# A graph-attention loop with two groups in its body, rings of two and one group of look-ahead

### What is the reference?

```python
h = (x_flat @ W_gat).reshape(M, HEADS, NUM_EXPERTS)
a_src = (h * att_src).sum(-1)
a_dst = (h * att_dst).sum(-1)
e = jax.nn.leaky_relu(a_src[src] + a_dst[dst], negative_slope=0.2)
e_max = jax.ops.segment_max(e, dst, num_segments=M)
ee = jnp.exp(e - e_max[dst])
denom = jax.ops.segment_sum(ee, dst, num_segments=M)
alpha = ee / (denom[dst] + 1e-16)
msg = h[src] * alpha[:, :, None]
agg = jax.ops.segment_sum(msg, dst, num_segments=M).reshape(M, HEADS * NUM_EXPERTS) + b_gat
```

### What was edited?

The body of the loop holds two groups in place of four and runs twice as often, the rings have two buffers, and the look-ahead is one group. TensorE multiplies the picks of group g+1 ahead of the placed product of group g. The wait of the picks for the read of the picks before them is dropped, and VectorE waits for the placed product of the group before ahead of its new masks.

```diff
--- before.py
+++ after.py
@@ -201,8 +201,8 @@
     SORTS = 2
     SC = EC // SORTS
     SLOTS = 8
-    DEPTH = 4
-    LEAD = 2
+    DEPTH = 2
+    LEAD = 1
     EP = EC + (LEAD + DEPTH) * SLOTS
     LOW, HIGH = 64, TP // 64
     COUNTED = 256
@@ -439,7 +439,7 @@
             chain.step(nc.vector.tensor_copy(eights[:, 0:1], count[:, 0:1]))
             chain.step(nc.vector.tensor_scalar(count[:, 0:1], count[:, 0:1], float(SORTS), None, ALU.mult))
             chain.step(nc.vector.tensor_scalar(trips[:], count[:, 0:1], float(DEPTH - 1), None, ALU.add))
-            chain.step(nc.vector.tensor_scalar(trips[:], trips[:], 2, None, ALU.arith_shift_right))
+            chain.step(nc.vector.tensor_scalar(trips[:], trips[:], 1, None, ALU.arith_shift_right))
             n_eights = dve.value_load(eights[0:1, 0:1], min_val=1, max_val=SC // 8)
             sections = [key[:, c * SC:(c + 1) * SC] for c in range(SORTS)]
             with dve.Fori(0, n_eights) as i:
@@ -878,7 +878,7 @@
         local2 = lambda name, shape, dt=F32: sb(name, shape, dt, inner)
         mark2 = lambda name: sem(name, inner)
         ring = lambda name, n, shape, dt=F32: [local2("%s%d" % (name, q), shape, dt) for q in range(n)]
-        idx = ring("idx", DEPTH, [P, SLOTS], U32)
+        idx = ring("idx", 2, [P, SLOTS], U32)
         got = ring("got", DEPTH, [P, SLOTS, FIELDS])
         is_lo = ring("is_lo", DEPTH, [P, SLOTS, P])
         is_hi = ring("is_hi", DEPTH, [P, SLOTS, TILES])
@@ -920,7 +920,7 @@
                         if j == SLOTS - 3:
                             pool.wait_ge(got_free, g1 + 1)
                             pool.sem_inc(pool_passed, 1)
-                            nc.gpsimd.tensor_copy(idx[(q + 1) % DEPTH][:],
+                            nc.gpsimd.tensor_copy(idx[(q + 1) % 2][:],
                                                   edge_src[:, ds(i * (DEPTH * SLOTS) + SLOTS * (q + 1), SLOTS)]).then_inc(idx_ready, 1)
 
         @block.tensor
@@ -956,6 +956,8 @@
                     pe.wait_ge(hot_ready, g1 + LEAD)
                     pe.wait_ge(turned_copied, g1 + (LEAD - 1))
                     turn(q + LEAD)
+                    pe.wait_ge(turned_copied, g1 + LEAD)
+                    pick(q + LEAD)
                     for j in range(SLOTS):
                         if j % HALF_SLOTS == 0:
                             pe.wait_ge(placed_ready, i * (2 * DEPTH) + (2 * q + 1 + j // HALF_SLOTS))
@@ -965,9 +967,6 @@
                                 placed[q % 2][:, j, k * HALF:(k + 1) * HALF, :].rearrange("p t f -> p (t f)"),
                                 start=False, stop=False)
                     mm.then_inc(summed, 1)
-                    pe.wait_ge(turned_copied, g1 + LEAD)
-                    pe.wait_ge(picks_read, g1)
-                    pick(q + LEAD)
             for k in range(2):
                 nc.tensor.matmul(bank(4 + k)[:, 0:260], zeros[:, 0:P], zeros[:], start=False, stop=True)
 
@@ -1031,7 +1030,7 @@
                     step(nc.vector.scalar_tensor_tensor(logit[:], logit[:], 0.2, logit[:], ALU.mult, ALU.max), 3)
                     nc.vector.tensor_tensor(logit[:, 0], logit[:, 0], logit[:, 1], ALU.subtract).then_inc(exp_wanted, 1)
 
-                    dve.wait_ge(summed, g1 + 2)
+                    dve.wait_ge(summed, g1 + LEAD)
                     masks(q + LEAD, i * (DEPTH * SLOTS) + SLOTS * (q + LEAD))
                     dve.wait_ge(exp_given, g1)
                     weight4 = message[q % 2][:, :, 16:20].rearrange("p j (h a) -> p j h a", a=1).broadcast_to([P, SLOTS, HEADS, 4])
```

### What did one profiled run look like?

How to read it: one execution, slowest core, us unless ns; L and a number is a source line. 1 busy time by engine, 2 the same in 40 slices (tenths; PEclk the granted TensorE clock), 3 DMA queues, 4 the chain that set the end, 5 groups by cost and what they waited for, 6 DMA issues and landing times. The chain is left out here.

```text
span 1224.5 us, 18990 instructions
## 1 busy us (share of the span) xinstructions
PE 915.3 (75%) x7093; PEld 656.0 (54%) x7093; DVE 804.0 (66%) x1589; ACT 364.9 (30%) x603; POOL 224.3 (18%) x200
## 2 busy tenths in 40 slices
PE   0996489846988982945659947395986799977996
PEld 0996448845777771233446416363776455542332
DVE  7999934336888876749962997725233588734556
ACT  3443032111101113420023010314552556654551
POOL 2000050007777740000000917001000000000000
PEclk9998695567999996986658988567555789977998
DMA  9850006000001110000000000000000000000001
GB/s 212 155 98 14 1 10 153 18 9 9 8 8 8 8 5 0 1 1 0 1 1 1 0 0 1 1 1 1 1 0 0 1 2 2 2 0 1 2 1 28
DMA packets 39661, 23.30 MB, mean 19 GB/s; under 512 B 21670, under 2 KB 38054, under 8 KB 39334
## 3 DMA queue, kind: packets, MB, share of 16 engines
q1 hardware_dynamic: 35494, 21.00, 8.4%
q0 software_dynamic: 4096, 1.32, 1.7%
HBM read 21.20 MB, written 1.10 MB: 18 GB/s over the span
## 5 line engine op out<-in xcount | busy, mean ns | idle before, releaser
L917 POOL DMA_INDIRECT got<-node_table,idx x128 | 128.9, 1007 | 37.4 <-issue 34.0
L963 PE MATMUL psum<-placed,is_lo 128*128 128x260 f32 x512 | 120.8, 396 | 16.5 <-DVE placed L1045 16.5
L963 PEld LDWEIGHTS psum<-placed,is_lo 128*128 128x128 f32 x512 | 99.2, 196 | 35.3 <-DVE placed L1045 20.0
L326 PE MATMUL psum<-hi_masks,lo_masks 128*128 128x128 fp8e4 x1024 | 59.6, 222 | 27.9 <-DVE hi_masks L410 27.4
L1045 DVE TENSOR_TENSOR placed<-is_hi,psum 128x2080 f32<-128x2080 f32 x32 | 72.8, 2318 | 2.5 <-DVE psum L1038 2.2
L326 PEld LDWEIGHTS psum<-hi_masks,lo_masks 128*128 128x128 fp8e4 x1024 | 58.7, 99 | 29.3 <-DVE hi_masks L410 27.8
L1310 ACT ACTIVATE e_hidden<-psum,w_f3b 128x832 f32<-128x832 f32 x64 | 57.8, 950 | 47.8 <-PE psum L1253 47.8
L1253 PE MATMUL psum<-x_stacked,padded 64*128 64x416 f32 x256 | 58.9, 582 | 4.1 <-ACT e_hidden L1310 2.2
L314 PE MATMUL psum<-by_col,w_tok 64*64 64x204 f32 x800 | 37.3, 342 | 31.3 <-ACT by_col L365 30.8
L1840 DVE COPY mine<-w_f2w 128x129 f32 x128 | 25.2, 241 | 53.6 <-ACT h L1885 36.2
L548 PE MATMUL psum<-ident,tok 128*64 128x128 f32 x130 | 23.6, 366 | 47.6 <-DVE tok L521 47.6
(11 more groups left out here) (485 smaller groups left out, 2013.5 us busy)
## 6 DMA issues: line engine op xcount, KB each, us to landing
rows<-in_x SPq DMA_DIRECT2D x48, 224.0 KB, 6.6
got<-node_table,idx POOLq DMA_INDIRECT x128, 2.5
padded<-in_L_ffn_W SPq DMA_DIRECT2D x17, 64.0 KB, 2.3
e_dst<-in_L_ffn_edge_index SPq DMA_DIRECT2D x1, 1024.0 KB, 4.9
e_src<-in_L_ffn_edge_index SPq DMA_DIRECT2D x1, 1024.0 KB, 7.5
w_tok<-in_L_tok_weight SPq DMA_DIRECT2D x2, 400.0 KB, 8.8
w_f1wd<-in_L_ffn_Wd SPq DMA_DIRECT2D x2, 256.0 KB, 4.0
w_f3w<-in_L_ffn_W SPq DMA_DIRECT2D x8, 64.0 KB, 2.2
```

Source lines behind the costliest of these rows:

```text
L326: mm = nc.tensor.matmul(bank(4)[:, 0:P], lo[:, P * j:P * (j + 1)], hi[:, :, 8 * j:8 * j + 8], start=(c == 0 and j == 0), stop=(c == COUNTI ...
L917: nc.gpsimd.indirect_dma_start(got[q][:, j, :], None, table, bass.IndirectOffsetOnAxis(ap=idx[q][:, j:j + 1], axis=0)).then_inc(gathered[q ...
L963: mm = nc.tensor.matmul(bank(4 + k)[:, 0:260], is_lo[q][:, j, :], placed[q % 2][:, j, k * HALF:(k + 1) * HALF, :].rearrange("p t f -> p (t ...
```

### How fast was the old version?

| what | value |
|---|---|
| median of 3 runs | 1223.01 us (1220.78 to 1224.36) |
| profiled execution, its own time | 1226.31 us |
| its span | 1224.5 us |
| granted TensorE clock, mean of the span | 0.804 |
| busy, PE / VectorE / ScalarE / GpSimd | 915.3 / 804.0 / 364.9 / 224.3 us |
| indirect gathers (L917) | x128, 128.9 us busy |
| placed products (L963) | x512, 120.8 us busy |
| spreading of the message (L1045) | x32, 72.8 us busy, mean 2318 ns |

### Did it help?

The edit cost 3.5% of the run time.

The changed kernel took 1263.49 us (median of 4 runs, 1263.09 to 1274.26) beside 1223.68 us before (1220.78 to 1225.22): a ratio of 1.0354, 95% interval 1.0319 to 1.039.

A forecast was written before the change was run, and what follows sets the result against it. The prediction took a serial ring of masks, turn, copy, picks and product, 12.5 us a group, to bound the graph loop. 28 us over 15 groups, -1.3 and +4 made about 31 more: 1254 us, between 1244 and 1274.

The forecast's parts named there:

- 16 groups paced by the gathers at 10.63 us: Graph loop before the change: GpSimd's gathers set the pace, a group every 10.63 us, VectorE and TensorE close behind.
- the count: Graph loop: the number of groups stays 16, the body running eight times in place of four.
- The ring: Graph loop: masks, turn, product, copy idle and picks in series, 12.5 us a group, 28 us more over 15.
- The first groups at the lower clock: Start of the graph loop: first groups, still at the lower clock, are now on the ring, +4 us.
- The sum: Graph loop: 28 us over 15 groups, -1.3 for the last picks, +4 for the first groups, about 31 in all.
- a fall of the clock: Rival, whole loop: TensorE's idling halves its clock, ring near 21 us, time about 1380 us; one chance in fifteen.
- partial loss: Rival, graph loop: the clock falls only in part; given a chance beyond the one in fifteen, without a size.
- The last picks no longer trailing the last product: End of the graph loop: the last picks now stand ahead of the last product, -1.3 us.
- The jump back of the loop: Graph loop's back edge: it shows no gap, so eight passes cost nothing extra.
- The strongest way to the other side: Rival, graph loop: next masks start about 2 us sooner, gathers stay the limit, about 1222 us; same 0.04, faster 0.02.

### Why was the prediction right in its direction and its range, and where its sum missed?

The main cause is the ring of two masks. The masks say which node an edge of a group goes to; those of group g+1 are written over those of group g-1, so VectorE has to wait until the placed product of g-1 (the 32 matmuls that add up the messages) has ended; with the picks ahead of the product, masks, turn, copy, picks and product then follow each other once in every group. With nothing but the mask buffers made four (and four groups in the body) the time was 1224.9 us against 1224.1 for the kernel before and 1268.6 with two mask buffers in the same body. In the traces, of the 45.7 us that lie between the first and the last masks of the loop, the ring at full clock makes 25.2 (15 groups at 12.3 us in place of 10.62), a slower first group 3.6, and a fall of TensorE's granted clock in the twelve last groups 16.9.

- **The kernel before was read as 16 groups paced by the gathers at 10.63 us, and the count was held to stay.** Right: 512 matmuls of the placed product in both, and with four mask buffers VectorE waited for gathers again, 21.5 us in all.
- **The ring was put at 12.5 us, 28 us over 15 groups.** Right in kind and nearly in size: the groups that ran at full clock took 12.29 and 12.34 us, and with TensorE's idle time during the copy filled with matmuls 14 groups ran at 12.31 us. At 12.3 the ring costs 25 us over the 10.62 of before (159.37 / 15). That filled kernel took 24.7 us more than the kernel before.
- **The first groups at the lower clock were put at +4.** Right: the first period was 15.93 us, 3.6 above 12.3.
- **The step that failed is the clock of all the other groups.** The sum ran them at full clock. It had the idle time of TensorE right (3 us foreseen, 1.8 and 1.1 measured in a group of 12.3), but put it at nothing; a fall of the clock was only a rival, one chance in fifteen for the whole loop and an unpriced "partial loss". What came is partial and regular: from the fourth masks on, the clock fell to half in each group while TensorE waited for the copy, and the picks took 2.26 us in place of 1.27, the product about 7.65 in place of 7.24. Twelve groups took 164.5 us, 13.71 each, 1.41 above 12.3: 16.9 us that no term of the sum held. With 18 more matmuls in the copy's idle time the clock stayed at 1.00 and the time fell from 1263.5 to 1248.8 us; in the traces the stretch from the first masks in the loop to the next block fell from 219.8 to 200.0 us.
- **The last picks no longer trailing the last product was put at -1.3.** Wrong in sign: from the last masks to the next block it was +0.78, as the last group had the low clock as well. With the copy's idle time filled, and so at full clock, the same stretch was 13.32 us, -0.58 against before: the sign holds at full clock, at less than half the size.
- **The jump back of the loop was held to cost nothing.** Right: with four groups in the body and all else as changed the period was 13.35 us against 13.38.
- **The strongest way to the other side, masks that could start 2 us sooner,** did not come: they waited for the product in 15 of the loop's 16 groups, 64.5 us in total.

The sum was about 31 us for the loop and the loop cost 46.5, so the measured time lay 9.5 us above the forecast, though within its range. That it was not further off is in part luck: untouched stages ran 9.4 us shorter in the profiled execution, and ahead of the loop that went with a granted clock of 0.69 in place of 0.54 in the attention stage. With those stages as before, the loop alone would have put the time near 1270, still within the range but close to its end at 1274.

Why the clock fell is shown as far as this: at full clock TensorE idles 1.7 to 1.8 us for the masks and 1.1 for the copy in 12.3, and then it falls. With the 1.1 filled down to 0.28 it does not. With four mask buffers the 1.1 stays, in a period of 10.7; there it does not fall while TensorE idles 0.66 us or less ahead of the turn, and it falls in the one group of the steady loop in which a late gather made that 1.77 (picks 2.26 us). The kernel before has one fall too, in the one group of its steady loop with two gaps: there TensorE idled 0.25 us ahead of the turn and 1.59 behind it, and the product took 8.97 us in place of 7.28 (granted clock 0.58 from 402 to 404 us), while single gaps of up to 1.53 left it at 7.28:

```profile
390.69 7.28 PE L963 MATMUL psum<-placed,is_lo 128*128 128x260 f32 x32 [1.53 <-DVE placed L1045]
...
399.32 1.09 PE L934 MATMUL psum<-ident,is_lo 128*128 128x128 f32 x8 [0.25 <-DVE is_hi L1003]
402.00 8.97 PE L963 MATMUL psum<-placed,is_lo 128*128 128x260 f32 x32 [1.59 <-DVE placed L1045]
```

So no single gap of these sizes brought the clock down here, and behind the first group of a loop every fall came where two stood close together, though two were not always enough. That fits the Trainium skill, "TensorE: Matmul & The Clock Gate", part 1, which says that the default state is throttled and that activity releases the throttle; the trace agrees, since filler work in place of idling kept the clock at 1.00. Why two groups (the second and the third of the loop) had both gaps and escaped the fall before it came in each stays open, and the masks' gap filled with the copy's left open was not run with two mask buffers. The picks behind the product with rings of two were not run, so what the new order alone is worth is not known.

### What carries over to other kernels?

Before a ring is cut, follow who still reads the buffer that the next writer takes: if that reader is the longest step of the group, the cut puts it in series with everything behind the writer, and the period becomes the sum around the ring and no longer the busiest engine. When such a ring leaves TensorE idle at more than one place in each period, price it at the lower clock too, since the loss can then come in every period: here in the twelve last of 15. Depth can be cut where the reader is done early: two buffers for the gathered rows and one group of look-ahead were nearly free here (1224.9 us with them and four mask buffers, 1224.1 before), two for the masks were not.

### What did the runs show of the hardware?

More work on TensorE made the kernel faster: 18 matmuls whose results are overwritten, 0.99 us in each group, brought 1263.5 down to 1248.8 us, because the picks went from 2.26 to 1.27 us and the product from 7.65 to 7.24. Idle stretches of 1.8 and 1.1 us, neither of them long, were enough for the granted clock to fall to 0.50 for about 3 us in each group from the fourth masks on. A mean hides this: over the whole span the granted clock was 0.804 before and 0.802 after.
